# ScalarE instead of VectorE copies a tile's first rows out of PSUM in a two-layer graph kernel

**Profile.** The page is one execution under the profiler, slowest core; times in us unless marked ns, Lnnn a source line. Parts: engine busy times, 40 slices in busy tenths (PEclk is TensorE's granted clock), DMA queues, the critical chain, the costliest instruction groups (busy, mean ns, idle before and its releaser), DMA issues.

```text
span 727.1 us, 21374 instructions
## 1 busy us (share of the span) xinstructions
PE 635.6 (87%) x8679; PEld 573.8 (79%) x8679; DVE 620.0 (85%) x1878; ACT 434.2 (60%) x527; POOL 334.7 (46%) x343
## 2 busy tenths in 40 slices
PE   0599999899999999998999977779989989989992
PEld 0478887787878778787787867779989988988991
DVE  5967989999999999999999999995498769759764
ACT  4889999999899898997998955342020020011001
POOL 5007677677677675776776766400031022005000
PEclk9979999999999999999999996989999999999997
DMA  9857749649568487388496376200231061001001
GB/s 319 296 215 269 279 150 393 239 155 380 191 243 302 176 316 285 115 313 333 139 329 249 115 294 223 79 1 1 78 155 31 1 232 30 2 1 30 1 1 32
DMA packets 35607, 127.07 MB, mean 175 GB/s; under 512 B 6144, under 2 KB 18688, under 8 KB 31408
## 3 DMA queue, kind: packets, MB, share of 16 engines
q1 hardware_dynamic: 23328, 105.52, 38.7%
q0 software_dynamic: 9056, 18.56, 8.4%
q10 hardware_dynamic: 3120, 1.57, 0.7%
HBM read 104.60 MB, written 21.04 MB: 173 GB/s over the span
## 4 chain that ended last, share of the span: by engine, by line
PE 50%; DVE 28%; ACT 11%; issue 6%; DMA 3%; DVEq 1%; ACTq 0%; POOL 0%; POOLq 0%
PE psB L851 13%; PE psA L851 12%; PE psB L734 11%; DVE weights L1305 7%; DVE acc L982 5%; DVE row_max L1140 4%; PE psA L705 4%; ACT arena L485 3%; ACT arena L472 3%; PE psA L695 3%; ACT arena L479 3%; DMA G<-h_rows,idx 2%; PE psB L717 2%; PE psB L722 2%; DVE acc L1121 2%
## 5 line engine op out<-in xcount | busy, mean ns | idle before, releaser
L424 POOL DMA_INDIRECT G<-h_rows,idx x256 | 265.8, 1038 | 141.7 <-issue 110.3
L734 PE MATMUL psB<-h,arena 128*128 128x128 bf16 x3072 | 216.4, 221 | 11.9 <-DVE acc L982 9.9
L1305 DVE SCALAR_TENSOR_TENSOR weights<-r_all,lam,arena 128x1024 f32<-128x1024 f32 x128 | 178.9, 1428 | 38.8 <-PE psA L851 21.4
L734 PEld LDWEIGHTS psB<-h,arena 128*128 128x128 fp8e4 x3072 | 182.0, 99 | 29.1 <-DVE acc L982 20.6
L982 DVE TENSOR_TENSOR acc<-acc,psB 128x512 f32<-128x512 f32 x224 | 152.3, 680 | 22.4 <-PE psB L734 19.9
L485 ACT ACTIVATE arena<-psA 128x1024 fp8e4<-128x1024 f32 x128 | 132.8, 1037 | 10.0 <-PE psA L705 10.0
L851 PE MATMUL psA<-Whg,weights 128*128 128x129 f32 x1024 | 123.2, 284 | 14.2 <-DVE weights L1305 14.2
L851 PEld LDWEIGHTS psA<-Whg,weights 128*128 128x128 f32 x1024 | 121.5, 200 | 16.5 <-issue 14.6
L479 ACT ACTIVATE arena<-psA 128x1024 fp8e4<-128x1024 bf16 x128 | 130.4, 1031 | 5.6 <-PE psA L695 4.1
L851 PE MATMUL psB<-Whg,weights 128*128 128x129 f32 x1024 | 115.6, 275 | 7.0 <-DVE weights L1305 7.0
L851 PEld LDWEIGHTS psB<-Whg,weights 128*128 128x128 f32 x1024 | 114.7, 192 | 7.9 <-issue 5.5
(11 more groups left out here) (160 smaller groups left out, 598.2 us busy)
## 6 DMA issues: line engine op xcount, KB each, us to landing
arena<-in_adj SPq DMA_DIRECT2D x32, 2048.0 KB
maskT_rows<-arena SPq DMA_DIRECT2D x32, 512.0 KB
arena<-maskT_rows SPq DMA_DIRECT2D x4, 4096.0 KB, 14.3
G<-h_rows,idx POOLq DMA_INDIRECT x256
x_sb<-in_x SPq DMA_DIRECT2D x4, 512.0 KB, 6.3
h_rows<-r_all ACTq DMA_DIRECT2D x3, 512.0 KB, 8.0
out<-h SPq DMA_DIRECT2D x3, 512.0 KB, 3.2
h_rows<-r_all SPq DMA_DIRECT2D x1, 512.0 KB, 4.2
```

What stands on the lines that cost most here:

```text
L424: pool.indirect_dma_start(own_rows[:, b, k, :], None, h_ext, bass.IndirectOffsetOnAxis(ap=idx[:, b, k:k + 1], axis=0), bounds_check=N + P ...
L734: last = pe.matmul(p_G[c % 2][:, s * P:(s + 1) * P], first[:, t % 2, j, :], h3[:, j, part, :], start=part == 0, stop=part == 2)
L1305: V.scalar_tensor_tensor(weights[:, n % WB, :].rearrange("p (i r) -> p i r", i=SB), r_all[:, SP_ROWS * s:SP_ROWS * (s + 1)].rearrange("p ( ...
```

**Old kernel.**

- time, median of 3 runs: 728.8 us (728.58 to 731.6)
- time of the profiled execution: 728.91 us
- its span on the core: 727.1 us
- PE busy: 635.6 us (87%)
- DVE busy: 620.0 us (85%)
- ACT busy: 434.2 us (60%)
- POOL busy: 334.7 us (46%)
- mean granted TensorE clock: 0.969

**Task.**

```python
h = maximum(layernorm(x), 0)
x = x + where(has_nbr, max over j with adj[i, j] != 0 of h[j], 0)
h = maximum(layernorm(x), 0)
Wh = h @ W
e = leaky_relu(Wh @ a[:128] + (Wh @ a[128:]).T, 0.2)
attention = softmax(where(adj > 0, e, -9e15), axis=1)
x = x + elu(attention @ Wh)
```

**Patch.** DVE's `collect(t, 0)` is gone. ACT does the same copy of 128x512 f32 from PSUM into `acc` in a new `copy_first(t)`, which stands in ACT's order after the first quarter of the mask of tile t + 1 (`take_T(t + 1, 0)`) and before the second. It signals a semaphore of its own, for which PE waits before the third set (the same PSUM bank) and DVE before its first maximum. Since DVE now counts seven uses a tile in `first_used` and not eight, the other waits on it are renumbered. ACT also waits for the merge that last read this third of `acc`.

```diff
--- before.py
+++ after.py
@@ -46,6 +46,7 @@
     TS = T // CT
     GB = 4
     NB = T // GB
+    NM = NB - 1
     FIELDS = P // BITS
     KW = FIELDS + 2
     KEYS = T * KW
@@ -239,6 +240,7 @@
         final = sem("final")
         merged = sem("merged")
         first_ready = sem("first_ready")
+        first_copied = sem("first_copied")
         first_used = sem("first_used")
         h2_ready = sem("h2_ready")
         grp_mm = sem("grp_mm")
@@ -484,6 +486,15 @@
                 act.wait_ge(Q_ready, CT * t + k + 1)
                 act.activation(first[:, t % 2, k * TS:(k + 1) * TS, :], p_Q, ACT.Relu, saturate=False).then_inc(Q_copied, 1)
 
+            def copy_first(t):
+
+                act.wait_ge(first_ready, NB * t + 1)
+                if t == 0:
+                    act.wait_ge(zeros_stored, 16)
+                if t >= 3:
+                    act.wait_ge(merging, 3 * (t - 3) + 2)
+                act.activation(acc[:, t % 3].rearrange("p s d -> p (s d)"), p_G[0], ACT.Copy).then_inc(first_copied, 1)
+
             def norm_x(c):
                 act.wait_ge(var_ready, c + 1)
                 act.activation(rstd[:, c * XT:(c + 1) * XT], rstd[:, c * XT:(c + 1) * XT], ACT.Sqrt).then_inc(std_ready, 1)
@@ -577,6 +588,7 @@
             take_T(0, 3)
             take_Q(0, 2)
             take_Q(0, 3)
+            copy_first(0)
             act.wait_ge(norm_ready, 1)
             act.activation(bound[:], p_grp[:, 0:2], ACT.Sqrt, scale=float(D)).then_inc(bound_ready, 1)
             take_sign(1)
@@ -586,6 +598,9 @@
                 more = t + 1 < T
                 if more:
                     take_T(t + 1, 0)
+                if t:
+                    copy_first(t)
+                if more:
                     take_T(t + 1, 1)
                     take_Q(t + 1, 0)
                 if q == 3 and g >= 2:
@@ -726,8 +741,10 @@
             def rows_of_first(t, c):
                 if t == 0:
                     pe.wait_ge(h3_ready, c * GB // XT + 1)
-                if NB * t + c >= 2:
-                    pe.wait_ge(first_used, NB * t + c - 1)
+                if c == 2:
+                    pe.wait_ge(first_copied, t + 1)
+                elif t or c > 2:
+                    pe.wait_ge(first_used, NM * t + c - 2 if c > 2 else NM * t - 1 + c)
                 for s in range(GB):
                     j = c * GB + s
                     for part in range(3):
@@ -879,7 +896,7 @@
                 elif j % GR == 0:
                     pe.wait_ge(grp_copied, 4 * (j // GR + 1))
                 attend(0, j)
-            pe.wait_ge(first_used, NB * T)
+            pe.wait_ge(first_used, NM * T)
             pe.wait_ge(slots_known, NG)
             for s in range(1, NS):
                 if s >= 2:
@@ -974,11 +991,12 @@
                 return acc[:, t % 3].rearrange("p s d -> p (s d)")
 
             def collect(t, c):
-                dve.wait_ge(first_ready, NB * t + c + 1)
-                if c == 0:
-                    V.tensor_copy(acc_of(t), p_G[0]).then_inc(first_used, 1)
-                else:
-                    dve.wait_ge(first_used, NB * t + c)
+                if c:
+                    dve.wait_ge(first_ready, NB * t + c + 1)
+                    if c == 1:
+                        dve.wait_ge(first_copied, t + 1)
+                    else:
+                        dve.wait_ge(first_used, NM * t + c - 1)
                     V.tensor_tensor(acc_of(t), acc_of(t), p_G[c % 2], ALU.max).then_inc(first_used, 1)
 
 
@@ -1114,7 +1132,7 @@
                 rows_of = own_rows[:, t % 2, part * GB:(part + 1) * GB, :].rearrange("p k d -> p (k d)")
                 if part == 0:
                     dve.wait_ge(own_landed[t % 2], 16 * OWN * (t // 2 + 1))
-                    dve.wait_ge(first_used, NB * (t + 1))
+                    dve.wait_ge(first_used, NM * (t + 1))
                     V.tensor_tensor(acc_of(t), acc_of(t), rows_of, ALU.max).then_inc(merging, 1)
                 else:
                     wait_merge(t, "part0")
@@ -1171,7 +1189,6 @@
 
                 of = t - 2
                 g, q = t // GR, t % GR
-                collect(t, 0)
                 if q == 0 and g >= 1:
                     choose(g - 1)
                 find_most(t)
```

**Predicted.** The order between three nearly full engines, not one engine's sum, bounds the kernel; three tiles of four at +0.9 us and one at -0.7 make +2.0 per four, +12.5 over about 25 tiles: 741 us, range 722 to 755.

**Outcome.** The edit cost 6.2% of the run time.

The changed kernel takes 774.94 us (median of 4, 774.72 to 775.2), the one before 729.98 us beside it. The ratio is 1.0615, with a 95% interval of 1.0587 to 1.0643: 45 us slower, outside the range of 722 to 755 us.

A forecast was written before the change was run, and what follows sets the result against it.

The forecast's parts named there:

- the right sign: Whole kernel: the change makes it slower, 741 us, chance 0.66, against faster 0.22 and same 0.12.
- which wait ends last: ACT between two mask quarters: the copy waits for PE's first rows, in PSUM at 314.60, idling ACT about 0.9 us.
- the prediction's sum: Loop between prefix matmuls: 10.09 to the rows, copy 0.6, quarter 0.9, prefix copy 1.0 and 0.1, together 12.7 against 11.79.
- its 0.9 us for the rows: ACT, free of the first quarter since about 313.7, idles about 0.9 us until PE's rows are in PSUM.
- a gain in every fourth tile: Where DVE holds PE up, losing its 0.68 us copy gives time back: -0.7 us in one tile of four.
- the copy counts behind a wait: On ACT, after the wait for PE's rows, the copy adds 0.6 us and the prefix matmuls behind it slip.
- by busy time ACT would end near 96%: ACT in the tile loop: with the copy added, busy time alone near 96%, about where DVE is now.
- The copy itself: ACT's 128x512 copy out of PSUM: nearest row shows 0.62 us, perhaps 0.5 queued behind other work.

**Why the prediction had the right sign and was wrong by a factor of nearly four.**

**The main cause** of the 45 us is that ACT, at the head of its turn, now waits for DVE's merge of the tile three back, and makes its copy behind that wait, in front of the mask quarter on which PE's next prefix matmuls hang. The accumulator has three slots, and DVE frees the slot of tile t only with `half_max` at the end of tile t-1. While DVE made the copy itself that was settled by its own program order. On ACT it is a semaphore, and it closes a loop: DVE's `half_max`, ACT's copy, mask quarter and prefix copy, PE's prefix matmuls and the rows after them, DVE's maxima and merge, `half_max`. The kernel before with that wait and a copy of the same size put in at that place, and nothing else of the change, took 773.41 us, 6.05% more than before; the change gave 6.15%. The other way round, the changed kernel with a fourth slot, which takes the wait away, took 750.48 us, and with three slots and the copy moved behind that mask quarter and the prefix copy it took 738.85. The near agreement of 773.41 with 774.94 us is no proof that the rest of the change is worth nothing: ACT's wait for PE's rows and DVE's relief, both absent there, may cancel.

**Step that failed: which wait ends last.** The prediction priced one wait in the copy's place, that for PE's first rows, at 0.9 us a tile, and gave the wait for DVE's merge no term. The trace after has that wait ended by DVE's `half_max` in 20 of 32 tiles, 34.2 us, and by PE in 7, 12.4 us. Added alone to the kernel before, the wait for PE's rows costs 3.7 us, the wait for the merge 22 us. The diff names the condition (`merging`), and the trace before had its time, in the very turn the prediction read:

```profile
312.74 2.06 ACT L479 ACTIVATE arena<-psA 128x1024 fp8e4<-128x1024 bf16 x2
...
313.77 0.83 PE L734 MATMUL psB<-h,arena 128*128 128x128 bf16 x12
...
315.22 0.42 DVE L1125 TENSOR_TENSOR half_max<-acc 128x256 f32<-128x256 f32 x1
```

ACT is through the first of the two quarters at about 313.7, the rows are ready at 314.60, and `half_max` ends at 315.64. A copy in between would have waited 1.9 us and not 0.9. In the prediction's sum, which went from the prefix matmuls at 304.51 to the next ones by way of the wait, the copy, the quarter and the prefix copy, that makes 13.7 us (11.1 to the end of the wait, 2.6 behind it) instead of 12.7, so +1.9 a tile instead of +0.9. That is one turn; over all tiles the loop measured 1.62 us a tile longer.

Without the wait for the merge the prediction's account is much nearer: the changed kernel with four slots lost 20.3 us, where the prediction had 12.5. Even so this is not a confirmation of its 0.9 us for the rows, because that wait put alone into the kernel before cost 3.7 us.

**Step that failed: a gain in every fourth tile.** The prediction let one tile in four gain 0.7 us from a relieved DVE. DVE did lose 17.6 us of busy time, but its maxima idle 85.4 us instead of 22.4, and the kernel that kept DVE's copy and had wait and copy added on ACT was no slower than the changed one (773.41 against 774.94 us). No run shows a gain from the relief. The copy did not leave the loop either, it stands in it now on ACT.

**Right in kind: the copy counts behind a wait.** The prediction added the copy in full behind ACT's wait. Its remark that by busy time ACT would end near 96% had no bearing: ACT was busy 36.3 of 40 us before and 32.1 after. A copy of 0.60 us added to ACT in the same place with no new wait costs 3 us in all. Behind the wait for the merge the same copy costs 21 us more. From its start to that of the next instruction are 0.50 us; if it counts in full in each of the 28 tiles of that kernel that have the wait and the copy, that is, as an estimate, 14 us.

**The rest of those 21 us is probably, in part, the clock.** Four windows of 3 us in the changed kernel, around the 2.56 us for which PE was idle (busy us, count; the clock is the number before the DMA share):

```profile
276.00:279.00 3.00, 1.12 (x21) 0.95 (x17) 2.96 (x11) 1.89 (x3) 2.27 (x2) 1.00 0.15 46
279.00:282.00 3.00, 2.32 (x17) 1.79 (x18) 1.04 (x4) 2.72 (x4) 2.44 (x2) 0.59 0.71 197
282.00:285.00 3.00, 3.00 (x58) 2.61 (x57) 2.10 (x12) 2.25 (x3) 2.09 (x3) 0.84 1.18 429
285.00:288.00 3.00, 3.00 (x62) 2.63 (x59) 2.53 (x9) 3.00 (x3) 2.39 (x3) 1.00 0.81 276
```

PE works 1.12 us of the first, and then runs at half the full rate, 1.2 instead of 2.4 GHz, for some 3 us: two prefix matmuls take 1.01 us instead of 0.59, twelve row matmuls 1.49 instead of 0.83. The Trainium skill, in "TensorE: Matmul & The Clock Gate", Part 1, says that an idle PE falls back to 1.2 GHz and that work brings 2.4 GHz back. The trace agrees: 0.59 after the idle time, 0.84 in the first window in which PE was busy all 3.00 us, and 1.00 in the next. Summed over the first four groups of matmuls of this dip the loss is 1.7 us. In windows of 3 us, a dip being one window or two in a row with a granted clock under 0.9, the changed kernel has six between 100 and 460 us, the kernel before with wait and copy added has seven, the one with the wait alone two, and the kernel before none between 46 and 436 us, by when its last prefix matmuls are done. Five more dips at 1.7 us or less are up to 8.5 us. PE's busy time, for the same 8679 matmuls, is 645.4 us with wait and copy and 638.5 with the wait alone, 6.9 us more. No run kept the clock and had the wait and the copy, so this share is an estimate.

**The copy itself was sized well.** The prediction took 0.62 us for it, and it measured 0.60. The Trainium skill, in "VectorE: DVE Perf Modes", the section on the trn2 errata, gives 172 + 512 cycles at 1.2 GHz for ScalarE out of PSUM, which works out, as an estimate, at 570 ns, and 120 + 512 at 0.96 GHz for VectorE, 658 ns. The traces have 598 ns for ACT's copy, 5% more, and 682 for DVE's, 4% more. The difference of 84 ns is small beside the 1.62 us a tile that were lost.

**What stays open.** With a fourth accumulator slot, and so without the wait for the merge, the changed kernel still took 750.5 us, 20 us over before. Its trace has the prefix matmuls waiting 31.8 us for ACT's prefix copy, where the kernel before had 4.1, and no dip of the clock between 40 and 457 us, so these 20 us are not the clock. The wait for PE's rows alone makes 3.7 us and ACT's work alone 3.2. That the two together cost more than their sum, as wait and copy did for the merge, is likely, but it was not run.

**What to carry to other kernels.**

When an instruction moves to another engine, every order that was kept by its old engine's program order becomes a wait: list them all, the freeing of the output buffer as well as the arrival of the input, find each one's end in the trace before, and take the latest. Then ask what stands behind the new instruction on its new engine, since a wait holds all of that too; here the same copy two places later in ACT's order cost 9 us instead of 45. The price of added work is not its duration but depends on the gap it falls into: the same copy of 0.60 us, 30 times, cost 3 us on its own and 21 us behind the wait that closes the loop.

**What was unexpected of the hardware.**

The parts did not add up. The wait alone costs 3.1%, the copy alone 0.5%, both together 6.05%. A part of that is probably the clock: with the wait alone, PE's idle gaps at the prefix matmuls are up to 2.0 us and the clock dips two times in the loop; with both they are up to 2.5 us and it dips seven times. Where it dips, a gap is paid twice, once as idle time and once as slower matmuls behind it.
